# The order in which the transposes of the attention rows fill their PSUM bank

## The edit

For each head the bank `tr[h]` holds 512 elements in each partition: two sequences b, four segments s, 64 rows j of a segment, with j = a * 16 + r. Before, the transposes fill it in the order (b, s, j): a transpose writes two stretches of 64 elements. Now they fill it in the order (r, b, s, a), so the elements that a transpose writes one after the other lie 32 elements apart. ACT's copy and VectorE's subtraction walk through the bank from its first element to its last in both kernels. Their other operands lie in the tiles attT_hi and attT_lo, whose layout (r, u, g, h, a) is unchanged: before, consecutive elements of the walk lay 128 elements apart there; now four consecutive ones lie together, and the next four begin 8 elements on.

```diff
--- before.py
+++ after.py
@@ -210,11 +210,11 @@
 
         def runs(t, tb, h):
 
-            return t.rearrange("p r (u g h a) -> p u h g a r", u=2, h=HU, a=NA)[:, tb % 2, h]
+            return t.rearrange("p r (u g h a) -> p u h r g a", u=2, h=HU, a=NA)[:, tb % 2, h]
 
         def in_runs(t):
 
-            return t[:, :].rearrange("p (g a r) -> p g a r", a=NA, r=RUN)
+            return t[:, :].rearrange("p (r g a) -> p r g a", a=NA, r=RUN)
 
         def in_segments(t, c, tb):
 
@@ -1209,7 +1209,7 @@
                     pe.wait_ge(att_done, 2 * u + h + 1)
                     pe.wait_ge(app_read, 6 + 6 * u + 4 + h + 1)
                     for k in range(TPB):
-                        done = nc.tensor.transpose(tr[h][:, :].rearrange("p (b s j) -> p s b j", b=BPB, j=SEG)[:, k],
+                        done = nc.tensor.transpose(tr[h][:, :].rearrange("p (r b s a) -> p s b a r", b=BPB, s=TPB, a=NA)[:, k],
                                                    att[:, h, k, :], ident[:, :])
                     done.then_inc(attT_done, 1)
```

## What the kernel has to compute

```python
att = beta * att_mem + (1.0 - beta) * att_dot          # (B, H, SEG, DV)
out = att.reshape(Bsz, SEG, H * DV) @ Wo
...
g = silu(ffn(xn)); x = x + s * g
```

## Baseline

| | before |
|---|---|
| median time | 914.6 us |
| the profiled execution, its own time | 914.38 us |
| span of the profiled execution | 912.6 us |
| TensorE (PE) busy | 868.1 us, 95% |
| VectorE (DVE) busy | 655.2 us, 72% |
| ScalarE (ACT) busy | 542.4 us, 59% |
| GpSimd (POOL) busy | 659.1 us, 72% |
| mean granted TensorE clock | 0.998 |

### One profiled run, no edit

The page is one execution under the profiler, slowest core; times in us unless marked ns, Lnnn a source line. Parts: engine busy times, 40 slices in busy tenths (PEclk is TensorE's granted clock), DMA queues, the critical chain, the costliest instruction groups (busy, mean ns, idle before and its releaser), DMA issues.

```text
span 912.6 us, 19506 instructions
## 1 busy us (share of the span) xinstructions
PE 868.1 (95%) x6130; PEld 792.4 (87%) x6130; DVE 655.2 (72%) x1667; ACT 542.4 (59%) x1283; POOL 659.1 (72%) x591
## 2 busy tenths in 40 slices
PE   5989999999999999999999999999999999889997
PEld 3878989898989888898889888989898888889997
DVE  7788686878678877887687868787788777743323
ACT  4767565667566666666565656575666666633332
POOL 4699869878786878787977698677868799513223
PEclk9999999999999999999999999999999999999999
DMA  7400000000100010001000100001000000000112
GB/s 232 134 1 1 8 30 32 1 6 0 59 1 0 6 59 1 0 6 59 1 0 6 43 17 0 6 0 59 1 0 6 24 1 1 13 25 18 40 46 58
DMA packets 20762, 22.93 MB, mean 25 GB/s; under 512 B 1632, under 2 KB 18400, under 8 KB 20704
## 3 DMA queue, kind: packets, MB, share of 16 engines
q1 hardware_dynamic: 20704, 22.33, 7.7%
HBM read 15.76 MB, written 2.11 MB: 20 GB/s over the span
## 4 chain that ended last, share of the span: by engine, by line
PE 72%; DVE 18%; issue 5%; ACT 3%; DMA 1%; DVEq 1%; SPq 0%
PE pj L990 8%; PE pj L992 8%; PE pj L991 8%; PE cb L1154 6%; PE cb L1166 6%; PE sx L991 4%; PE sx L992 4%; PE sx L990 4%; PE sx L1037 4%; PE tr L1212 3%; PE sx L1194 3%; DVE mem L839 2%; DVE att L876 2%; DVE sig L790 2%; PE tr L1194 2%
## 5 line engine op out<-in xcount | busy, mean ns | idle before, releaser
L374 POOL TENSOR_SCALAR hit<-idx_now,small 128x544 f32<-128x544 int32 x128 | 273.8, 2139 | 9.5
L380 POOL TENSOR_TENSOR w_acc<-w_acc,hit 128x272 f32<-128x272 f32 x256 | 204.9, 821 | 13.2
L605 ACT ACTIVATE att_mem<-cb,small 64x128 f32<-64x128 f32 x256 | 92.9, 363 | 57.4 <-DVE small L847 51.1
L990 PE MATMUL pj<-xT_hi,w_hi 128*128 128x512 f32 x256 | 113.0, 442 | 3.1 <-DVE xT_lo L758 2.4
L854 DVE SCALAR_TENSOR_TENSOR delta<-cb,small,vb 64x128 f32<-64x128 f32 x256 | 89.7, 350 | 18.2 <-ACT att_mem L605 5.1
L992 PE MATMUL pj<-xT_hi,w_lo 128*128 128x512 f32 x256 | 102.3, 400 | 0.0
L991 PE MATMUL pj<-xT_lo,w_hi 128*128 128x512 f32 x256 | 101.8, 397 | 0.0
L540 ACT ACTIVATE prob<-sx,small 128x128 f32<-128x128 f32 x256 | 75.4, 409 | 43.6 <-DVE small L803 43.6
L889 DVE TENSOR_TENSOR attT_lo<-tr,attT_hi 128x512 fp32r<-128x512 f32 x64 | 73.0, 1142 | 36.8 <-ACT attT_hi L473 36.8
L473 ACT ACTIVATE v<-pj 128x512 f32<-128x512 f32 x64 | 37.7, 589 | 93.0 <-PE pj L992 93.0
L466 POOL TENSOR_TENSOR hT_lo<-h_f,hT_hi 128x512 fp32r<-128x512 f32 x24 | 32.4, 1354 | 80.4 <-ACT hT_hi L473 80.4
(11 more groups left out here) (145 smaller groups left out, 2543.8 us busy)
## 6 DMA issues: line engine op xcount, KB each, us to landing
idx_now<-looked SPq DMA_DIRECT2D x8, 272.0 KB, 2.4
looked<-w_acc SPq DMA_DIRECT2D x8, 272.0 KB, 2.4
xn<-in_L_attn_x SPq DMA_DIRECT2D x4, 512.0 KB, 8.4
w_raw<-in_L_attn_Wk SPq DMA_DIRECT2D x8, 256.0 KB, 2.8
w_raw<-in_L_attn_Wq SPq DMA_DIRECT2D x8, 256.0 KB, 3.2
w_raw<-in_L_attn_Wv SPq DMA_DIRECT2D x8, 256.0 KB, 3.5
xn<-in_L_attn_Wo SPq DMA_DIRECT2D x1, 2048.0 KB, 8.3
x_in<-in_L_attn_x SPq DMA_DIRECT2D x16, 128.0 KB, 2.7
```

What stands on the lines that cost most here:

```text
L374: nc.gpsimd.tensor_scalar(hit[:, k % 2, :], idx_now[:, :], float(k), lut_bc[:, k:k + 1], ALU.is_equal, ALU.mult).then_inc(hit_done, 1)
L380: done = nc.gpsimd.tensor_tensor(w_acc[:, cols], w_acc[:, cols], hit[:, k % 2, cols], ALU.add)
L605: nc.scalar.activation(att_mem[rows, h, seg - 1, :], cb[h][rows, b * V1:b * V1 + DK], ACT.Copy, scale=r_den[rows, h, b:b + 1])\
L990: mm(out_, a_hi, b_hi, start=first, stop=False)
```

## A guess before measuring

TensorE was taken as the bound, busy 868.1 of 912.6 us, so only its waits could be given back: 914.6 - 7 (memory sums) - 1 (tail) = 906.6, say 907 us, between 900 and 913 us.

## Measured

New time over old: 0.9897, so faster.

The changed kernel takes 905.23 us (median of four runs, 904.91 to 905.39), the kernel before 914.65 us (914.14 to 914.93) beside it. The ratio is 0.9897, with a 95% interval of 0.988 to 0.9914, so 9.4 us are gone.

The account below looks back on a forecast made before the run.

Parts of the forecast that it names:

- The readers' cost: ACT's and VectorE's reads of the bank: stretches of four elements take about 640 and 700 ns, from 1113 and 1142 ns.
- The transposes: TensorE's 256 transposes, busy for 39.3 us: count and size stay, and writing columns 32 elements apart is free.
- the rival: TensorE's transposes: the strided write doubles their 39.3 us, so the kernel takes about 946 us; chance of slower 0.10.
- The memory sums: TensorE's 10.7 us of waits for VectorE's memory sums (L839): about two thirds, 7 us, are given back.
- the two thirds: Share of the 10.7 us memory-sum waits given back, 7 us, because both attT_hi and attT_lo end sooner before mem_add(0).
- the remaining third: The part of the 10.7 us memory-sum waits not given back; it belongs to the later memory sums.
- The waits ahead of the transposes: TensorE's 8.6 us for the last attention row (L865) stay: behind mem_add(2) VectorE works gaplessly through operations the change leaves untouched.
- The tail: TensorE's 2.6 us wait for attT_lo at the kernel's tail falls by about 1 us.

## Afterwards

### Why the prediction came out as it did

**The cause.** The change made two readers faster, which is 60.6 us less work on two engines; 9.4 us came through, mostly by VectorE's half. TensorE is the bound, and its waits for VectorE's memory sums fell from 10.7 us to 5.0. VectorE's subtraction for the second head stands in its program right ahead of the memory sum for which TensorE waits; it fell from 1142 to 685 ns. With this instruction alone made fast the kernel took 907.1 us, with ACT's copy alone 910.2 us, with both 905.2 us, against 914.6 us. Each pair of heads runs through four blocks, t=0 to t=3, and a pass of VectorE's hardware loop ends between t=0 and t=1. The memory is applied three times in a block, and the sum ahead of the first application is the one that stands behind the subtraction. Timed from the first transposes of sig_k (L1140) of one block to those of the next, the blocks t=0 and t=2 got their whole gain from VectorE's half alone (187.7 to 184.9 and 184.6 to 182.5 us over seven blocks each).

**The readers' cost (said: about 640 and 700 ns with stretches of four).** Right: 619 and 685 ns. What counts is the side that is written in the SBUF (and, for VectorE, the high part read there with the same stretches). With the bank in the old order and only the readers' walk changed the kernel took 904.5 us, and with only the bank's order changed 915.0 us. The order of the bank, which the change is named after, contributes nothing. By the Trainium skill, "Vector Engine (DVE) Microarchitecture Reference", section 5.2 (Measured stream behaviour on trn2), an SBUF port keeps its full rate while consecutive elements come in runs of at least two adjacent words that start on an 8-byte boundary. The runs of four here agree, at 685 ns against 1142.

**The transposes (said: writing columns 32 apart is free; the rival gave 946 us if not).** Right. They took 278 ns before and after, and with the bank's order alone changed the ratio is 1.0001. The Trainium skill, "PSUM — Partial Sum Buffer", Specifications (TRN2), has it that a non-contiguous pattern slows matmuls down much; for these fp32 transposes the measurement decides otherwise.

**The memory sums (said: two thirds of 10.7 us, about 7).** The place was right and the size near: TensorE's wait fell by 5.7 us, to 5.0, and the time from block to block by 6.3. That it came so near is partly luck, since the two thirds were worked out from no row, and two steps within them failed. It was said that attT_hi and attT_lo both count there. In blocks 0 and 2 ACT's copy had ended over 1.1 us before VectorE came to it, and ACT's half alone left them at 187.6 and 184.1 us, 0.1 and 0.5 less than before. And it was said that the remaining third belongs to later memory sums. In fact 9.8 of the 10.7 us stood at the first application of the memory, and 4.1 of the 5.0 us that are left stand there too, all in block t=1. There a pass of VectorE's loop ends between the subtraction and the sum. The subtraction had ended 2.5 us behind the block's L1140, the sum began at 3.7 to 3.95 us, and VectorE idled 1.2 to 1.45 us between them; in the last block t=1, which stands outside the loop, it did not idle. A faster subtraction ahead of that gap gives nothing by itself. With GpSimd's additions (of the looked-up weights) cut down to two of 544 columns and ACT's copy fast, the subtraction ended at 2.50 us when slow and 2.02 when fast, and the sum began at 3.5 to 3.6 in both.

**The waits ahead of the transposes (said: the 8.6 us stay).** Right in size: 8.1 us. But it was said that nothing there depends on the change, and with ACT's copy alone made fast these waits fell to 6.5 us, as those of block t=1 went from 3.0 to 0.7.

**The tail (said: about 1 us).** Half of what came: the wait at the last output projection for attT_lo fell from 2.6 to 1.3 us, and that of the last block's L1140 for it, which the sum left out, from 1.5 to 0.7. In the traces 9.0 us are gone where the forecast had 8: 6.3 from block to block instead of 7, 2.1 in the tail instead of 1, and 0.6 ahead of the first block, which is scatter.

**Why VectorE was late at all.** This was not in the prediction. GpSimd adds up the looked-up weights of the feed-forward net beside the attention. With these additions cut down to two columns, TensorE waits at the first application of blocks 0 and 2 neither with slow nor with fast readers, and the change is worth 0.8 us in these blocks instead of 5.0. Over the whole kernel it is still worth 5.8 us (907.1 to 901.35): the tail and block 1 keep their part, and one trace with a granted clock of 0.95 in its tail leaves the exact share open. Beside such an addition VectorE's instructions with two SBUF inputs take 0.98 and 1.00 us, without it 0.56 and 0.42. In blocks 0 and 2 the faster subtraction made up for time that VectorE lost to GpSimd.

**Block 1, and what stays open.** Over the seven blocks t=1 ACT's copy alone gave 3.6 us, the whole change only 1.4. One part of the difference is one block, the last of the seven. It took 21.7 us before and 23.1 with the whole change, and with the additions cut 20.8 and 20.9. In the changed kernel an addition still runs there when the block begins, so GpSimd's v_first ends at 731.89 us, and TensorE, whose L1154 reads it, starts right behind it after 1.27 us of idling (the profile names no releaser; that it waits for v_first is read from the times and the kernel):

```profile
728.33 1.91 POOL L380 TENSOR_TENSOR w_acc<-w_acc,hit 128x272 f32<-128x272 f32 x2
730.31 1.58 POOL L390 TENSOR_TENSOR v_first<-v,beta 64x256 f32<-64x256 f32 x2
...
731.99 1.11 PE L1154 MATMUL cb<-v_first,sig_kn 128*128 128x258 f32 x4 [1.27 <-issue]
```

In the six others ACT's copy alone gave 4.1 us and the whole change 2.7. Part of it is where VectorE stands against GpSimd: the 3.0 us of waits ahead of the transposes in block 1 are 0.2 us with the additions cut. Before, two of its instructions fell beside an addition; these are VectorE's and GpSimd's rows of the timeline of the kernel before:

```profile
455.42 1.67 POOL L380 TENSOR_TENSOR w_acc<-w_acc,hit 128x272 f32<-128x272 f32 x2
455.59 0.87 DVE L793 SCALAR_TENSOR_TENSOR sig<-e_x,r_x 128x256 f32<-128x256 f32 x1
...
456.38 0.86 DVE L797 SCALAR_TENSOR_TENSOR sig<-e_x,r_x 128x128 f32<-128x128 f32 x1
```

With ACT's half alone they ended just before it began (in that kernel's timeline L801 and L805 are the same two lines, and L388 the addition):

```profile
453.38 0.41 DVE L801 SCALAR_TENSOR_TENSOR sig<-e_x,r_x 128x256 f32<-128x256 f32 x1
...
453.71 0.28 DVE L805 SCALAR_TENSOR_TENSOR sig<-e_x,r_x 128x128 f32<-128x128 f32 x1
453.81 1.55 POOL L388 TENSOR_TENSOR w_acc<-w_acc,hit 128x272 f32<-128x272 f32 x2
```

That makes 1.04 us of VectorE's time in one block. With the whole change they are as short there (0.42 and 0.28 us), so this pair does not tell the two kernels apart. And with the additions cut, ACT's faster copy still brought 1.5 us over the seven blocks, all of it at the memory sum: VectorE's gap at the end of a pass was 1.02 to 1.10 us with it and 1.24 to 1.50 with the slow copy. Why ACT's copy moves that gap no run here settles.

### What to carry to other kernels

Look at which side of a reordering copy is scattered: with single elements in the SBUF it took 1113 ns, with stretches of four 619, while scattered reads and writes of a PSUM bank made no difference, so it was enough to change the order in which the readers walk. Of 60 us of work saved on two engines only 9.4 came through; how much depended on the place of the instruction in its engine's program. Ahead of a result that another engine waits for, it counts only as far as the engine is late; moved behind that result, the slow subtraction cost 21.5 us more and the fast one 8.5. Look also for a gap between the instruction and the result: behind the end of a loop pass a faster subtraction moved nothing. And ask why an engine is late: here a neighbour on GpSimd had about doubled two instructions ahead of it, and without that neighbour the saving in two of the four blocks fell from 5.0 to 0.8 us.

### What the runs showed of the hardware

- Single elements 32 apart in a PSUM bank are written by TensorE's fp32 transposes in 278 ns, as are stretches of 64. ACT and VectorE read a bank with steps of 16 (618 and 685 ns) as fast as in order (619 and 685 ns).
- The step of a write into the SBUF decides: 1113 ns on ACT for 512 single elements 128 apart, 619 for stretches of four; 1142 and 685 ns on VectorE, which also reads attT_hi in that pattern. With the bank read in steps of 32 as well, the slow readers stayed at 1112 and 1140 ns.
- A VectorE instruction with two SBUF inputs beside a GpSimd TENSOR_TENSOR: 0.98 us for 384 elements where it otherwise takes 0.56, 0.87 us for 256 (0.41), and 0.86 us for 128 (0.28). VectorE's instructions that read a PSUM bank nearly kept theirs: attT_lo took 1.15 to 1.18 us beside an addition and 1.07 to 1.12 with GpSimd idle. By the Trainium skill, "SBUF — State Buffer", section "SBUF: two separate sides", a VectorE instruction with two SBUF inputs and a GpSimd instruction that reads the SBUF share a port pair that is locked for a whole instruction, and the later one is held up. The additions agree with it: what VectorE lost, 0.42 to 0.58 us, is less than one of them lasts (0.77 us). GpSimd's comparison L374 does not: it too reads the SBUF and lasts 2.10 us, and L788 mostly kept its time beside it (median 0.55 us of 25 in the kernel before, 0.56 with GpSimd idle); there the measurement decides.
- The end of a pass of VectorE's hardware loop: in the six blocks with one the memory sum began 3.7 to 3.95 us behind the block's L1140, in the block t=1 outside the loop at 3.26, and in the blocks t=3 at 2.69.
